# Two half tiles of the adjacency kept in SBUF from the first reading, and multiplied there in fp32

## The diff under test

Two half tiles above the diagonal, the first halves of (0,1) and of (2,3), are loaded in the first reading into the second half of y1's place instead of the ring, one after the other. Each is multiplied there in fp32, (0,1) behind the product of (1,1) and (2,3) behind that of (3,3), with the kept sum fed in by identity matmuls, and the sum kept again. Those two halves are not loaded in the second reading, which has 54 halves. The second kept half is loaded once the first has been multiplied; y1's fifth part, which lies on the same place, is loaded three tiles later in the order, once both have been multiplied.

```diff
+    PARKED_HALVES = [(0, 1, 0), (2, 3, 0)]
...
+    HIGH_HALVES = [(k, j, h) for k in range(1, SUPERS) for j in range(right_of(k)) for h in range(2)
+                   if (down(k), down(k) + 1 + j, h) not in PARKED_HALVES]
+
     def row_start(k):
-        return sum(2 * right_of(i) for i in range(k))
-
-    def high_tiles():
-        return [(k, j) for k in range(1, SUPERS) for j in range(right_of(k))]
+        return sum(kk < k for kk, j, h in HIGH_HALVES)
+
+    def tile_no(v):
+        return TILES1 + sum(h == HIGH_HALVES[v][2] for k, j, h in HIGH_HALVES[:v])
...
+        half_park = at("half_park", A + HCOLS * WORD, [P, HCOLS])
...
         def tile_half(n, h, start=0, size=HCOLS):
+            if (*TILE[n], h) in PARKED_HALVES:
+                return half_park[:, start:start + size]
...
             for n in range(TILES1):
                 for k in range(SUPERS):
-                    if n == (LAST_OF[k - 1] + 1 if k > 0 else 2):
+                    if n == (LAST_OF[k - 1] + (4 if k == HALF else 1) if k > 0 else 2):
+                        if k == HALF:
+                            sp.wait_ge(s_park_half, len(PARKED_HALVES))
                         sp.dma_start(y1[:, k * SB:(k + 1) * SB], x_in[:, k * SB:(k + 1) * SB]).then_inc(s_x, 16)
...
-                    elif RING_NO[n] >= SLOTS // 2:
-                        free = tile_used(ring_tiles[RING_NO[n] - SLOTS // 2], h)
+                    elif (ii, gg, h) in PARKED_HALVES:
+                        free = [(s_park_half, i) for i in [PARKED_HALVES.index((ii, gg, h))] if i > 0]
+                    else:
+                        held = [m for m in ring_tiles[RING_NO[n] % 2:RING_NO[n]:SLOTS // 2] if (*TILE[m], h) not in PARKED_HALVES]
+                        if held:
+                            free = tile_used(held[-1], h)
                     load_half(n, ii, gg, h, tile_half(n, h), free)
...
+            def keep_parked_half(n):
+                ii, gg, h = PARKED_HALVES[n]
+                at_ps = KEPT_NO[ii, gg] % 2 * SB
+                act.wait_ge(s_park_half, n + 1)
+                nc.scalar.copy(conv1_t[:, ii * SB:(ii + 1) * SB], prod_ps[:, at_ps:at_ps + SB]).then_inc(s_low, 1)
...
+            def parked_half(n):
+                ii, gg, h = PARKED_HALVES[n]
+                at_ps = KEPT_NO[ii, gg] % 2 * SB
+                pe.wait_ge(s_low, KEPT_NO[ii, gg] - 1)
+                pe.wait_ge(s_low, KEPT_NO[ii, ii] + 1)
+                for c in range(SB // BANK):
+                    nc.tensor.matmul(prod_ps[:, at_ps + c * BANK:at_ps + (c + 1) * BANK], ident[:, :],
+                                     conv1_t[:, ii * SB + c * BANK:ii * SB + (c + 1) * BANK],
+                                     start=True, stop=False)
+                for b in range(HALF):
+                    for c in range(SB // BANK):
+                        last = nc.tensor.matmul(prod_ps[:, at_ps + c * BANK:at_ps + (c + 1) * BANK],
+                                                y1[:, (gg * PER + h * HALF + b) * F:(gg * PER + h * HALF + b + 1) * F],
+                                                half_park[:, b * SB + c * BANK:b * SB + (c + 1) * BANK],
+                                                start=False, stop=b == HALF - 1)
+                last.then_inc(s_park_half, 1)
...
                 low_half(p, 1)
+                for n, (ii, gg, h) in enumerate(PARKED_HALVES):
+                    if PRODUCT[p] == (gg, gg):
+                        parked_half(n)
```

More of the change, by code:

```diff
@@ L172, in resnorm_graph_kernel, with row_kept @@
     KEPT = [p for p in range(LOW) if PRODUCT[p][0] < SUPERS - 1 or PRODUCT[p][1] == SUPERS - 1]
-    KEPT_NO = {PRODUCT[p]: i for i, p in enumerate(KEPT)}
+    KEPT_TILES = []
+    for p in KEPT:
+        KEPT_TILES.append(PRODUCT[p])
+        KEPT_TILES += [(ii, gg) for ii, gg, h in PARKED_HALVES if PRODUCT[p] == (gg, gg)]
+    KEPT_NO = {tile: i for i, tile in enumerate(KEPT_TILES)}
+    HALVES_DONE = 2 * LOW + row_start(SUPERS)
+    def row_kept(ii):
+        return max(i for i, tile in enumerate(KEPT_TILES) if tile[0] == ii) + 1
     def low_done(p, h):
@@ L328, in resnorm_graph_kernel @@
         s_prod_half = sem("product_halves_done")
+        s_park_half = sem("parked_halves_multiplied")
         s_y1h = sem("y1_upper_parts_ready")
@@ L438, in _ @@
                             free = tile_used(TILE_NO[ii - 1, ii - 1], h)
-                    elif RING_NO[n] >= SLOTS // 2:
-                        free = tile_used(ring_tiles[RING_NO[n] - SLOTS // 2], h)
-                    load_half(n, ii, gg, h, tile_half(n, h), free)
[L443 to L447, removed]
+                    elif (ii, gg, h) in PARKED_HALVES:
[4 more added lines that the diff above has]
+                            free = tile_used(held[-1], h)
+                    load_half(n, ii, gg, h, tile_half(n, h), free)
+            for v, (k, j, h) in enumerate(HIGH_HALVES):
+                free = tile_used(ring_tiles[v // 2 - 2], h) if v < SLOTS else [(s_prod_half, high_done(raw_before[v]))]
+                load_half(tile_no(v), down(k), down(k) + 1 + j, h, whole_slot(v), free)
             sq_flat = sq_rows.rearrange("r (q g b) p -> g r q (b p)", g=4, b=BANK // P)
@@ L673, in upper_half @@
             def upper_half(v):
-                act.wait_ge(s_tile[v % 2], (TILES1 + v // 2) * 16 + 16)
+                act.wait_ge(s_tile[HIGH_HALVES[v][2]], tile_no(v) * 16 + 16)
                 if v < 2:
@@ L691, in _ @@
                     keep_product(p)
+                for n, (ii, gg, h) in enumerate(PARKED_HALVES):
+                    if PRODUCT[p] == (gg, gg):
+                        keep_parked_half(n)
             upper_y(SUPERS - 1)
@@ L709, in _ @@
                         square(k)
-            act.wait_ge(s_prod_half, 2 * PROD2)
+            act.wait_ge(s_prod_half, HALVES_DONE)
             for c in (4, 5, 6):
@@ L903, in add_row @@
                 dve.wait_ge(s_prod_half, high_done(row_start(k + 1) - 1))
-                dve.wait_ge(s_low, KEPT_NO[down(k), down(k)] + 1)
+                dve.wait_ge(s_low, row_kept(down(k)))
                 target = conv1_t[:, down(k) * SB:(down(k) + 1) * SB]
@@ L915, in lap @@
                 if k == 0:
-                    dve.wait_ge(s_low, len(KEPT))
+                    dve.wait_ge(s_low, len(KEPT_TILES))
                 elif k < SUPERS - 1:
@@ L989, in _ @@
             lap(LAST)
-            dve.wait_ge(s_prod_half, 2 * PROD2)
+            dve.wait_ge(s_prod_half, HALVES_DONE)
             def lower_z(count):
@@ L1284, in high_pass @@
             def high_pass(k, j, h, q, i, still, moving):
-                v = row_start(k) + j * 2 + h
+                v = HIGH_HALVES.index((k, j, h))
                 for b in range(q * 2, q * 2 + 2):
@@ L1290, in high_pass @@
                             prod_ps[:, at_ps:at_ps + BANK], still(b), moving(v, b * SB + c * BANK, BANK),
-                            start=j == 0 and h == 0 and i == 0 and b == 0,
+                            start=v == row_start(k) and i == 0 and b == 0,
                             stop=j == right_of(k) - 1 and h == 1 and i == 2 and b == HALF - 1)
@@ L1295, in high_half @@
             def high_half(k, j, h):
-                v, gg = row_start(k) + j * 2 + h, down(k) + 1 + j
+                v, gg = HIGH_HALVES.index((k, j, h)), down(k) + 1 + j
                 pe.wait_ge(s_y1h, gg)
@@ L1308, in high_half @@
                 done.then_inc(s_prod_half, 1)
[L1310 to L1324, removed]
+            for v, (k, j, h) in enumerate(HIGH_HALVES):
+                if v == row_start(k):
+                    if k < 3:
+                        pe.wait_ge(s_low, len(KEPT_TILES) - 1)
+                    else:
+                        pe.wait_ge(s_row_added, k - 2)
+                high_half(k, j, h)
+                for q in range(SUPERS - 1):
+                    if v == LAYER_AT[q]:
+                        first_layer(q)
+                    if v == LAYER_AT[q] + 4:
+                        squares(q)
+                if v == LAYER_AT[LAST - 1] + 5:
+                    transpose_sq(LAST, rows_ps)
             first_layer(LAST)
```

## What the kernel has to compute

```python
def _lap_mul(A, x):
    d = 1.0 / jnp.sqrt(jnp.sum(A, axis=-1))
    return d[:, None] * (A @ (d[:, None] * x))
z = leaky_relu(_lap_mul(A, x) @ W1 + b1, 0.1)          # first product with A
d2 = max(sq[:, None] + sq[None, :] - 2.0 * (z @ z.T), 0)
S = exp(-sqrt(d2 + 1e-10) / 2)                          # the 4 largest of each row kept, the rest 0
out = _lap_mul(S + A, x) @ W2 + b2                      # second product with A
return layernorm(x + out)
```

## Where the time went without the edit

| what | value |
|---|---|
| median of 3 runs | 2751.3 us (2745.98 to 2754.16) |
| the profiled execution, its own time | 2746.8 us |
| its span, first to last instruction | 2745.0 us |
| mean granted TensorE clock | 0.984 of full speed |
| TensorE busy | 2552.0 us, 93% |
| VectorE busy | 2287.4 us, 83% |
| ScalarE busy | 1300.9 us, 47% |
| HBM read | 691.78 MB |
| DMA share (mean of 16 queues), 0 to 100 us | 0.98, 409 GB/s |
| DMA share 200 to 300 us | 0.95, 392 GB/s |
| DMA share 240 to 250 and 250 to 260 us | 0.80 and 0.87 |
| DMA share 400 to 450, 600 to 650, 650 to 700 us | 0.99, 0.98, 0.75 |
| load of a ring half of 2 MB, issue to landing | 9.7 us median |
| L1211 waits of TensorE for ring tiles | 54.0 us in all |

### Profiler output for the unedited kernel

How to read it: one execution, slowest core, us unless ns; L and a number is a source line. 1 busy time by engine, 2 the same in 40 slices (tenths; PEclk the granted TensorE clock), 3 DMA queues, 4 the chain that set the end, 5 groups by cost and what they waited for, 6 DMA issues and landing times.

```text
span 2745.0 us, 25263 instructions
## 1 busy us (share of the span) xinstructions
PE 2552.0 (93%) x10010; PEld 1669.0 (61%) x10010; DVE 2287.4 (83%) x1105; ACT 1300.9 (47%) x1625; POOL 918.7 (33%) x759
## 2 busy tenths in 40 slices
PE   0479898999999999999999999999999999999998
PEld 0234343344578886567777777777777765656665
DVE  6978889888678887999999999999999995465555
ACT  0000000000366665567676766666676653554653
POOL 0000000000000000045556555555555555677770
PEclk9989999999999999999999999999999999999999
DMA  9999999999689994023434343434334359999996
GB/s 400 382 409 392 396 392 410 395 401 375 258 346 351 358 353 176 1 86 114 131 113 126 114 125 119 125 123 123 121 120 128 115 180 370 392 343 385 378 383 218
DMA packets 108023, 701.91 MB, mean 256 GB/s; under 512 B 14226, under 2 KB 26562, under 8 KB 66434
## 3 DMA queue, kind: packets, MB, share of 16 engines
q1 hardware_dynamic: 98402, 679.09, 65.6%
q0 software_dynamic: 9504, 21.22, 2.2%
HBM read 691.78 MB, written 8.47 MB: 255 GB/s over the span
## 4 chain that ended last, share of the span: by engine, by line
PE 63%; DVE 4%; ACT 1%; issue 0%; DMA 0%; ACTq 0%; DVEq 0%
PE score_ps L1337 26%; PE prod_ps L1398 14%; PE prod_ps L1383 11%; PE prod_ps L1289 7%; PE score_ps L1330 3%; DVE top_at L1022 1%; DVE top L1018 1%; PE score_ps L1460 1%; PE prod_ps L1448 0%; DVE unit_lower L1100 0%; DMA y_lagged<-y_rows 0%; ACT row_out L833 0%; DVE row_out L1146 0%; PE score_ps L1265 0%; PE score_ps L1275 0%
## 5 line engine op out<-in xcount | busy, mean ns | idle before, releaser
L598 POOL TENSOR_TENSOR lower_quarters<-quarters,upper_piece 128x512 fp32r<-128x512 f32 x464 | 591.6, 1298 | 467.3 <-ACT upper_piece L725 467.3
L1211 PE MATMUL prod_ps<-ring,y 128*128 128x512 f32 x672 | 313.9, 626 | 54.0 <-DMA ring<-adj_tiles 54.0
L767 ACT COPY scores_even<-score_ps 128x1024 f32<-128x1024 f32 x256 | 259.8, 1016 | 194.0 <-PE score_ps L1337 188.7
L1337 PE MATMUL score_ps<-z_h 128*128 128x512 f32 x1024 | 351.2, 424 | 0.0
L767 ACT COPY scores_odd<-score_ps 128x1024 f32<-128x1024 f32 x256 | 259.8, 1016 | 188.8 <-PE score_ps L1337 186.5
L867 DVE TENSOR_TENSOR half_sum<-ring 128x4096 f32<-128x4096 f32 x57 | 252.2, 4425 | 100.7 <-DMA ring<-adj_tiles 100.7
L637 POOL DMA_INDIRECT gathered<-y_rows,top_at x256 | 293.8, 1148 | 96.6 <-issue 77.5
L1337 PE MATMUL score_ps<-z_l,z_h 128*128 128x512 f32 x1024 | 322.7, 397 | 0.0
L1337 PE MATMUL score_ps<-z_h,z_l 128*128 128x512 f32 x1024 | 317.1, 391 | 0.0
L1018 DVE MAX8 top<-scores_odd 128x8 f32<-128x8192 f32 x32 | 278.2, 8693 | 30.2 <-ACT scores_odd L767 29.8
L1022 DVE FIND_INDEX8 top_at<-top,scores_even 128x8 uint32<-128x8192 f32 x32 | 277.9, 8685 | 0.0
(11 more groups left out here) (143 smaller groups left out, 3845.4 us busy)
## 6 DMA issues: line engine op xcount, KB each, us to landing
ring<-adj_tiles SPq DMA_DIRECT2D x170, 2048.0 KB, 9.7
unit_raw<-adj_tiles SPq DMA_DIRECT2D x140, 1024.0 KB, 8.3
quarters<-adj_tiles SPq DMA_DIRECT2D x232, 512.0 KB, 4.0
park<-adj_tiles SPq DMA_DIRECT2D x14, 2048.0 KB, 9.7
x_y<-x_part SPq DMA_DIRECT2D x12, 512.0 KB, 5.3
y<-x_part SPq DMA_DIRECT2D x8, 512.0 KB, 10.6
work<-d_row POOLq DMA_DIRECT2D x8, 512.0 KB, 8.2
y_rows<-x_y SPq DMA_DIRECT2D x8, 512.0 KB, 5.4
```

What stands on the lines that cost most here:

```text
L598: nc.gpsimd.tensor_tensor(lower_quarters[:, b, at_c], quarters[:, b, at_c], upper_pieces[i % UP][:, :].bitcast(fp32), ALU.subtract).then_i ...
L767: nc.scalar.copy(scores[t % 2][:, c * SB:(c + 1) * SB], score_ps[:, c % 2 * SB:(c % 2 + 1) * SB]).then_inc(s_evac, 1)
L1211: last = nc.tensor.matmul(place(c * BANK), stationary(b), moving(b * SB + c * BANK), start=start and b == 0, stop=stop and b == HALF - 1)
L1337: last = nc.tensor.matmul(score_ps[:, n % 4 * BANK:(n % 4 + 1) * BANK], still[:, t * P:(t + 1) * P], moving[:, n * BANK:(n + 1) * BANK], s ...
```

## Expected

Adjacency-tile transfers were taken to bound the first reading until about 730 us, then TensorE the second. Delays 37 + 27, less 11 saved, made 53; less some 4 regained, +49 us: 2800 us, range 2780 to 2815.

## Timing with the edit

New time over old: 1.0195, so slower.

The change makes the kernel slower: 2801.01 us (median of 6 runs, 2799.03 to 2808.13) against 2748.51 us (median of 6, 2742.85 to 2754.16). The ratio is 1.0195, 95% interval 1.0181 to 1.0208, and the difference 52.5 us.

A forecast was written before the change was run, and what follows sets the result against it.

The forecast's parts named there:

- The two waits and their ends: In SyncE's ordered loads: tile (2,3) waits until 277.4 us, y1's fifth part with (4,6) until 513.2 us before earlier delay.
- The first stop: First reading, load of tile (2,3): queues stand about 40 us, some 3 lost before too, so 37 us of delay stay.
- The second stop: First reading, load of y1's fifth part and tile (4,6): queues stand 29 us, about 27 net, handed to the second reading.
- Some 4 us regained: Deduction from the summed delay: transfers regain some 4 us where TensorE's backlog had slowed them.
- The saving: Second reading: two of 56 half tiles are removed, each costing TensorE 5.4 us, so 11 us go.
- The added fp32 work: First reading on TensorE: each kept half adds half an fp32 product and the old sum's feed, 8.6 us each.
- The strongest way to the other side: Four ring slots and queued products cover both waits; only the 11 us count, ending at 2740; faster by over 0.3%: 4%.

## Review

### Why the prediction was right in its main step, and where it missed

The change was predicted to cost time because two loads have to wait for products that come late in TensorE's order, and because all other loads stand behind these two. That is what happened, and it is the main cause: with the two waits alone, no half kept and no work added, the kernel took 2796.24 us, 46.4 us more than the kernel before, where the whole change cost 52.5. The forecast was 2800 us and the measured time 2801.01. That they lie 1 us apart is in part luck: the forecast difference was 49 us, put on a median of 2751.3 for the kernel before, and measured were 52.5 us on one of 2748.51.

**The two waits and their ends: held.** Forecast were ends at 277.4 us and at 513.2 plus the first delay. The stopped loads were issued at 278.38, and at 545.72, which is 513.2 + 32.5. With each kept half multiplied one product (15.4 us) earlier, the kernel took 2772.37 us: TensorE's two standstills fell from 25.52 to 11.46 and from 17.40 to 2.42 us, and the loss from 52.5 to 22.5. So the loss hangs on when the waits end; the same work was done in both.

**The first stop, 37 us of delay forecast: a little too large.** The product behind it, (2,1), began 35.1 us late, and by the product of (3,3) 32.4 us were left (523.21 against 490.86). On the way it first grew: TensorE came out of its standstill at the lower clock (0.50 granted from 290 to 300 us), the product of (2,1) took 15.82 us where it had taken 13.90, and the next one began 38.5 us late (325.16 against 286.71). Then 6.1 us were regained, while TensorE still waited for data between products and the queues moved more than before (424 to 427 GB/s from 300 to 400 us, before 403 and 378).

**The second stop, 27 us forecast: 26.1** (58.5 at the product of (4,3) less 32.4). Of the two halves kept, each alone shows which stop is whose. With (2,3) alone the kernel took 2774.44 us, 24.6 more than before; with (0,1) alone 2751.56, no difference. The two sums, 24.6 and 1.7, fall 26 us short of the whole 52.5. What is missing is the first stop: it exists only when both are kept, since it is the second half's load waiting for the first one's place.

**"Some 4 us regained": this step had the wrong sign.** Behind the first stop 2.7 us were regained in all, but behind (4,3) the delay grew from 58.5 to 62.9 us, so that over both 1.7 us were lost. Most of the 4.4 came at once: after 17.40 us without a matmul TensorE went on with a granted clock of 0.56 (560 to 570 us), the product of (4,3) took 15.92 us where it had taken 13.90, and TensorE then waited 1.96 us for data where it had waited 0.73. Of the clock's two levels the rows show both, 0.50 of full speed (1.2 GHz) and 1.00 (2.4 GHz); a slice at 0.56 lay mostly at the lower one. The Trainium skill, TensorE: Matmul & The Clock Gate, section "Part 1: The HAM clock gate", has the same two levels, the lower one for an idle array; the trace agrees, with 0.50 in the wholly idle stretch of 290 to 300 us and 1.00 throughout 230 to 280.

**The saving, 11 us: 10.4.** From the first matmul of the second reading to the last first layer it is 339.4 us before and 329.0 after; two halves at the 5.4 us that the spacing of the passes gave would be 10.8. A half left out alone saved less, 2.8 us for (0,1) and 4.0 for (2,3), in one execution each.

**The added fp32 work: no term of its own, and rightly so in the full change.** The prediction counted the 8.6 us of each half only by when the waits end. With the change they lay inside the two stops and came out there, 8.5 and 9.0 us against the kernel with the waits alone. But such work is not free where it stops no load either. The kernel with only (0,1) kept had been expected 3 to 6 us faster, its 8.6 us of work hidden where TensorE waited for data anyway. It gained nothing: 5.5 of the 8.6 us came out behind the work, and the waits for data stayed about as long. The DMA share fell to 0.28 at 280 to 290 us, where it had been 0.90. TensorE frees the ring's slots, so its delay can move the loads too; that this is the reason is read from the program and this one trace, and no run tested it by itself.

The sum as measured: waits alone 46.4, less 10.4 saved, leaves 16.5 of the 52.5 us for the added work. By its length that is 2 x 8.6 = 17.2, by which the two waits end later. Not run: how the same two halves would do in places of their own, where no load waits. Nor was it tried what the fp32 work costs without the saving.

The strongest way to the other side, that slots and queued products cover both waits, failed on TensorE's order: the queued products and the feed behind them lasted until 280 us, but the tile that was missing, (2,1), came 27 us after the issue that the wait had held back, since three tiles' loads, (2,3), (2,4) and (2,1), stood in the same line.

### What to carry to other kernels

Where one engine issues all loads in order, a wait put before one load is a wait before all that follow. Ask when it ends in the order of the engine that releases it, and compare that with the time at which the loads already issued will have landed. A buffer that is used twice in a stage bound by transfers must be released before the transfers ahead of its second load have ended; here multiplying both kept halves 15.4 us earlier took the loss from 52.5 to 22.5 us. And idle time of an engine that waits for data is not surely free room for work, when this engine also frees the slots into which the data comes: 5.5 of 8.6 us came out behind such work.

### What the runs showed of the hardware

A stretch can show TensorE at 10.00 of 10.00 us and a clock of 1.00 while the queues stand at 0.00; the queues stood from 240 us on, and the cost came 40 us later, at 280, as 25.5 us of standstill.

After the first stop the queues moved 424 to 427 GB/s from 300 to 400 us, at a share of 1.00 to 1.01, where the kernel before had 403 and 378 at 1.00 and 0.94. So its first reading was not held by the queues alone. That it lacked free slots now and then is read from the order of the loads and not tested. What a stop costs comes back only slowly: 6.1 us within the 198 us from the product of (3,1) to that of (3,3).

The Trainium skill, Trainium Architecture — The Big Picture, section "Inside one NeuronCore", says that each engine has its own instruction stream and that they meet only through semaphores. The trace agrees: SyncE held its stream at one wait for 50.9 us (227.5 to 278.4), while TensorE went on at 10.00 of 10.00; from 254 us on, when the product of (7,0) had ended, no slot of the ring was in use any more.
